# Masked attention over 6144 nodes: one GpSimd pass makes 32-bit mask codes, and GpSimd makes all low parts of v

**Trace summary.** The page is one execution under the profiler, slowest core; times in us unless marked ns, Lnnn a source line. Parts: engine busy times, 40 slices in busy tenths (PEclk is TensorE's granted clock), DMA queues, the critical chain, the costliest instruction groups (busy, mean ns, idle before and its releaser), DMA issues.

```text
span 922.5 us, 26099 instructions
## 1 busy us (share of the span) xinstructions
PE 906.1 (98%) x7566; PEld 659.9 (72%) x7566; DVE 814.5 (88%) x1626; ACT 744.0 (81%) x1468; POOL 705.6 (76%) x587
## 2 busy tenths in 40 slices
PE   7989999999999999999999999999999999999997
PEld 4466777777777777777777777777777777777776
DVE  6998889988998899889988998898889888988985
ACT  5987888888888888888888888888888888888885
POOL 5999878787778877887788778877887788788712
PEclk9999999999999999999999999999999999999999
DMA  9789999999999999999999999999999999999965
GB/s 343 232 224 257 279 267 278 257 287 266 286 278 267 272 273 273 267 272 273 276 273 267 269 274 274 275 260 276 276 268 265 276 274 278 260 270 269 278 105 100
DMA packets 360361, 242.46 MB, mean 263 GB/s; under 512 B 321808, under 2 KB 340368, under 8 KB 341904
## 3 DMA queue, kind: packets, MB, share of 16 engines
q1 hardware_dynamic: 353136, 238.87, 100.9%
q10 hardware_dynamic: 7200, 3.28, 1.5%
HBM read 160.50 MB, written 3.15 MB: 177 GB/s over the span
## 4 chain that ended last, share of the span: by engine, by line
PE 93%; DVE 2%; DMA 2%; SPq 2%; issue 1%; ACT 0%; DVEq 0%; ACTq 0%
PE ps_s L900 38%; PE ps_o L948 26%; PE ps_o L950 13%; PE ps_t L923 13%; DMA pT_dma<-split 2%; SPq L353 1%; PE ps_t L967 1%; DVE probs L695 1%; PE ps_s L977 1%; DMA nodes_raw<-in_L_gnn_input_dram 0%; DVE v L763 0%; DVE pT_lo L718 0%; DVE split L724 0%; PE ps_o L967 0%; DVE pT_hi L714 0%
## 5 line engine op out<-in xcount | busy, mean ns | idle before, releaser
L695 DVE CUSTOM_DVE_ANT_0 probs<-ps_s,absent 128x1024 f32<-128x1024 f32 x288 | 351.4, 1220 | 49.6 <-PE ps_s L900 42.8
L900 PE MATMUL ps_s<-yT_hi,hT 128*128 128x512 f16 x1152 | 389.2, 379 | 1.0 <-DVE chunk_max L695 0.9
L460 POOL TENSOR_SCALAR absent<-present 128x2048 bf16<-128x2048 bf16 x141 | 294.3, 2087 | 34.9 <-POOL present L451 34.3
L587 ACT ACTIVATE pT_hi<-ps_t 128x512 f16<-128x512 f32 x281 | 167.7, 597 | 156.0 <-PE ps_t L923 155.9
L451 POOL TENSOR_SCALAR present<-adj_i 128x2048 bf16<-128x2048 int32 x144 | 273.6, 1900 | 13.3 <-DMA adj_i<-in_adj_dram 13.3
L948 PE MATMUL ps_o<-v,pT_dma 128*128 128x256 f16 x1152 | 222.1, 273 | 5.2 <-DMA pT_dma<-split 2.9
L557 ACT ACTIVATE ps_t<-probs,neg_max,exp_scale 128x512 f32<-128x512 f32 x285 | 220.3, 773 | 2.6 <-DVE neg_max L705 1.2
L900 PE MATMUL ps_s<-yT_lo,hT 128*128 128x512 f16 x576 | 218.3, 379 | 0.0
L718 DVE TENSOR_TENSOR pT_lo<-ps_t,pT_hi 128x512 f16<-128x512 f32 x284 | 194.3, 684 | 21.8 <-ACT pT_hi L587 20.4
L948 PE MATMUL ps_o<-v,pT_hi 128*128 128x256 f16 x1152 | 205.9, 273 | 0.9 <-DVE pT_lo L718 0.8
L950 PE MATMUL ps_o<-v,pT_dma 128*128 128x128 f16 x1152 | 206.5, 220 | 0.0
(11 more groups left out here) (82 smaller groups left out, 508.8 us busy)
## 6 DMA issues: line engine op xcount, KB each, us to landing
adj_i<-in_adj_dram SPq DMA_DIRECT2D x144, 1024.0 KB, 5.3
pT_dma<-split SPq DMA_TRANSPOSE x288, 3.5
nodes_raw<-in_L_gnn_input_dram SPq DMA_DIRECT2D x6, 512.0 KB, 6.7
x_res<-in_x_dram SPq DMA_DIRECT2D x48, 64.0 KB, 3.9
out_dram<-fin ACTq DMA_DIRECT2D x48, 64.0 KB, 2.5
x_ln<-in_x_dram SPq DMA_DIRECT2D x46, 64.0 KB, 5.0
hT<-h_split SPq DMA_TRANSPOSE x45, 5.0
x_ln<-in_x_dram ACTq DMA_DIRECT2D x2, 64.0 KB, 3.0
```

Source lines behind the costliest of these rows:

```text
L460: nc.gpsimd.tensor_scalar(by_block(absent[:, c, :]), by_row(flags(s, c)), -ABSENT, ABSENT, ALU.mult, ALU.add).then_inc(absent_done, 1)
L587: nc.scalar.activation(pT_hi[:, p % BANKS, :], turn_area(k, at), ACT.Copy).then_inc(hi_done, 1)
L695: nc.vector.tensor_tensor_reduce(out=probs[:, s, j * SCORE:(j + 1) * SCORE], in0=ps_s[j % 2][:, :], in1=absent[:, c, part * SCORE:(part + ...
L900: made = nc.tensor.matmul(ps_s[j % 2][:, q * 512:(q + 1) * 512], hT[:, s, part, :], y[:, cols], start=(part == 0 and y is yT_hi), stop=(pa ...
```

**Old kernel.**

| what | value |
|---|---|
| time, median of 3 runs (lowest to highest) | 925.75 us (924.42 to 926.75) |
| time of the profiled execution: its span | 922.5 us |
| PE, DVE, ACT, POOL busy, of the span | 98%, 88%, 81%, 76% |
| share of the chain that ended last: PE, DVE, DMA | 93%, 2%, 2% |
| DVE mask, 128x1024, x288, mean of one | 1220 ns |
| DVE low part of v, 128x512, x3, mean of one | 1903 ns |
| ACT mask pass instead of GpSimd's, in time: start and length | 47.44 us, 2.23 us |
| first PE transpose of step 1 (step 0 is over) | 64.56 us |
| high parts of v on ACT: start of the first, length | 21.36 us, 1.57 us |
| first adjacency flags on POOL start | 15.16 us |

**Task.**

```python
h = jnp.maximum(_layernorm(x, axis=-1), 0.0)          # x: 6144 x 128 f32
anchor_adj = jnp.einsum('md,de,ne->mn', h, weight, nodes)   # 6144 x 6144
scores = jnp.where(adj > 0, anchor_adj, -2**32 + 1)   # adj: 6144 x 6144 int32, 0 or 1
atten = softmax(scores / 0.07, axis=1)
out = x + atten @ nodes                                # nodes: 6144 x 128 f32
```

**Patch.** GpSimd makes the mask in one pass from the int32 adjacency straight to a uint32 code: adj * (-2^40) + 2^39, stored saturated, which is 0 where the edge is present and the largest uint32 (about 2^32) where it is absent. The pass reads with a stride of four elements and writes in order. The codes have a buffer of their own, 4 bytes an element; the flags, the bf16 masks and the three passes of ScalarE are gone. The scale of h falls from 2^12 to 2^-3 (and that of y by its exponent), so that scores are small beside the code. The next load of an adjacency buffer now waits for the code, which itself waits until DVE has used the code before it. All four low parts of v are GpSimd's; the order of its work in the head is new. Four small tiles that only the head uses share the buffer of a turned tile.

```diff
-    H_SCALE = 2.0 ** 12
-    Y_TOP = 14
-    ABSENT = 2.0 ** 64
+    H_SCALE = 2.0 ** -3
+    Y_TOP = 3
+    PRESENT_STEP = -2.0 ** 40
+    ABSENT = 2.0 ** 39
...
-        absent = sb("absent", [P, CONVS, CONV], bf16)
-        present = sb("present", [P, 2, CONV], bf16)
+        codes = sb("codes", [P, CONVS, CONV], uint32)
...
             def early_adj(n):
-                sp.wait_ge(present_done, n + 1)
+                sp.wait_ge(coded, n + 1)
                 load_adj(n // CONVS + 1, n % CONVS)
...
-            def find_present(u, s, c):
+            def convert(u, c):
                 pool.wait_ge(adj_in[c], u * 16 + 16)
...
-                nc.gpsimd.tensor_scalar(flags(s, c), adj_i[:, c, :], 1.0, 0.0, ALU.min, ALU.max)\
-                    .then_inc(present_done, 1)
-
-            def make_absent(u, s, c, free):
-                pool.wait_ge(present_done, u * CONVS + c + 1)
-                if free:
+                if not (isinstance(u, int) and u == 0):
                     pool.wait_ge(masked, u * SCORES + (PER_CONV * (c + 1) - SCORES))
                 pool.sem_inc(pool_waited, 1)
-                nc.gpsimd.tensor_scalar(by_block(absent[:, c, :]), by_row(flags(s, c)), -ABSENT, ABSENT,
-                                        ALU.mult, ALU.add).then_inc(absent_done, 1)
+                nc.gpsimd.tensor_scalar(by_block(codes[:, c, :]), by_row(adj_i[:, c, :]), PRESENT_STEP, ABSENT,
+                                        ALU.mult, ALU.add).then_inc(coded, 1)
...
             for c in range(CONVS):
-                if c == 2:
-                    pool.wait_ge(absent_done, 1)
-                convert(0, 0, c, False)
-            pool.wait_ge(absent_done, 2)
-            find_present(1, 1, 0)
-            pool.wait_ge(absent_done, 3)
-            find_present(1, 1, 1)
-
-            make_absent(1, 1, 0, True)
+                convert(0, c)
             v_lo_pool(0)
-            pool.wait_ge(absent_done, 4)
-            find_present(1, 1, 2)
-            make_absent(1, 1, 2, True)
+            convert(1, 0)
+            v_lo_pool(1)
+            convert(1, 1)
+            convert(1, 2)
             make_h(2, 0)
-
-            find_present(2, 0, 0)
-            v_lo_pool(1)
-            find_present(2, 0, 1)
+            convert(2, 0)
             v_lo_pool(2)
+            convert(2, 1)
+            v_lo_pool(3)
...
-                    in0=ps_s[j % 2][:, :], in1=absent[:, c, part * SCORE:(part + 1) * SCORE],
+                    in0=ps_s[j % 2][:, :], in1=codes[:, c, part * SCORE:(part + 1) * SCORE],
...
-                    if at == 0 and z == 1:
-                        v_lo(FIRST_V_VECTOR + 1)
                     lo_p(t, CYCLE * z, at)
-                    if at == 0 and z == 1:
-                        v_lo(FIRST_V_VECTOR + 2)
...
             def product(t, par, k, at):
                 if at == 0:
-                    part = k // PART_TURNS
-                    if part in V_POOL:
-                        pe.wait_ge(v_lo_pool_done, V_POOL.index(part) + 1)
-                    else:
-                        pe.wait_ge(v_lo_done, k - FIRST_V_VECTOR + 1)
+                    pe.wait_ge(v_lo_pool_done, k // PART_TURNS + 1)
```

More of the change, by code:

```diff
@@ L21, in gnn_masked_attention_kernel @@
     fp32 = mybir.dt.float32
-    bf16 = mybir.dt.bfloat16
     fp16 = mybir.dt.float16
     int32 = mybir.dt.int32
+    uint32 = mybir.dt.uint32
     ALU = mybir.AluOpType
@@ L81, in gnn_masked_attention_kernel @@
     H_TENSOR = 3
-    V_POOL = (0, 2, 3)
-    V_VECTOR = (1,)
-    FIRST_V_VECTOR = V_VECTOR[0] * (TURNS // PARTS)
     HEAD = 3
@@ L132, in gnn_masked_attention_kernel @@
         ident = sb("ident", [P, P], fp32)
-        w = sb("w", [P, D], fp32)
-        wT = sb("wT", [P, D], fp32)
         minus_half = sb("minus_half", [P, 1], fp32)
-        absent_top = sb("absent_top", [P, 1], fp32)
         stats = sb("stats", [P, 2, 6], fp32)
@@ L166, in gnn_masked_attention_kernel @@
         exp_scale = sb("exp_scale", [P, 1], fp32)
-        spread_w = sb("spread_w", [P, P], fp32)
-        spread_nodes = sb("spread_nodes", [P, P], fp32)
+        head_only = pT_dma[:, D_HALVES - 1, :, :].rearrange("p b n -> p (b n)").bitcast(fp32)
+        w, wT, spread_w, spread_nodes = [head_only[:, i * P:(i + 1) * P] for i in range(4)]
         nodesT = probs[:, 1, :]
@@ L188, in gnn_masked_attention_kernel @@
         half_done = sem("half_done")
[L189 to L192, removed]
+        coded = sem("coded")
         stats_done = sem("stats_done")
@@ L226, in gnn_masked_attention_kernel @@
         v_hi_done = sem("v_hi_done")
-        v_lo_done = sem("v_lo_done")
         v_scaled = sem("v_scaled")
@@ L362, in next_adj @@
                     if has(at, 3):
-                        sp.wait_ge(present_done, t * CONVS + (2 * CONVS + c + 1))
+                        sp.wait_ge(coded, t * CONVS + (2 * CONVS + c + 1))
                         load_adj(t + 3, c)
@@ L399, in _ @@
             nc.gpsimd.memset(minus_half[:, :], -0.5).then_inc(half_done, 1)
-            nc.gpsimd.memset(absent_top[:, :], ABSENT).then_inc(top_set, 1)
             pool.wait_ge(ident_zero, 1)
@@ L436, in split_h, with v_lo_pool @@
                     .then_inc(h_split_done, 1)
-            def flags(s, c):
-                return present[:, (s + c) % 2, :]
-            def find_present(u, s, c):
+            def convert(u, c):
                 pool.wait_ge(adj_in[c], u * 16 + 16)
[L444 to L450, removed]
-                nc.gpsimd.tensor_scalar(flags(s, c), adj_i[:, c, :], 1.0, 0.0, ALU.min, ALU.max)\
-                    .then_inc(present_done, 1)
-            def make_absent(u, s, c, free):
-                pool.wait_ge(present_done, u * CONVS + c + 1)
-                if free:
+                if not (isinstance(u, int) and u == 0):
                     pool.wait_ge(masked, u * SCORES + (PER_CONV * (c + 1) - SCORES))
                 pool.sem_inc(pool_waited, 1)
-                nc.gpsimd.tensor_scalar(by_block(absent[:, c, :]), by_row(flags(s, c)), -ABSENT, ABSENT,
-                                        ALU.mult, ALU.add).then_inc(absent_done, 1)
[L463 to L469, removed]
+                nc.gpsimd.tensor_scalar(by_block(codes[:, c, :]), by_row(adj_i[:, c, :]), PRESENT_STEP, ABSENT,
+                                        ALU.mult, ALU.add).then_inc(coded, 1)
+            def v_lo_pool(i):
                 blocks = slice(i * PART, (i + 1) * PART)
@@ L474, in v_lo_pool @@
                                         ALU.mult, ALU.mult).then_inc(v_scaled, 1)
-                pool.wait_ge(v_scaled, n + 1)
+                pool.wait_ge(v_scaled, i + 1)
                 nc.gpsimd.tensor_tensor(v[:, blocks, 1, :], nodes_raw[:, blocks, :], v[:, blocks, 0, :], ALU.subtract)\
@@ L518, in step @@
                     if at != 0:
-                        convert(t + 2, par, 1, True)
+                        convert(t + 2, 1)
                 if has(at, 3):
@@ L523, in step @@
                 if has(at, 2):
-                    convert(t + 2, par, 2, True)
+                    convert(t + 2, 2)
                 if has(at, 3):
-                    convert(t + 3, 1 - par, 0, True)
+                    convert(t + 3, 0)
                 if at == LAST - 1:
@@ L593, in y_hi @@
                                      scale=y_scale).then_inc(y_hi_done, 1)
[L595 to L600, removed]
             for u in range(2):
@@ L617, in _ @@
                     v_hi((k - 5) // 2)
-            act.wait_ge(top_set, 1)
-            early_absent(1, 1)
             for g in range(2):
@@ L633, in step @@
                 for z in range(CYCLES):
-                    if at == 0 and z > 0:
-                        early_absent(2, z - 1)
                     hi_p(t, CYCLE * z, at)
@@ L685, in mask @@
                 c = j // PER_CONV
[L686 to L689, removed]
-                else:
-                    dve.wait_ge(absent_done, u * CONVS + (c - 2))
+                dve.wait_ge(coded, u * CONVS + (c + 1))
                 dve.wait_ge(scores_made, u * SCORES + (j + 1))
@@ L756, in y_lo @@
                     .then_inc(y_lo_done, 1)
[L758 to L765, removed]
             def y_scales():
@@ L882, in step @@
                                 invert_sum(t, par)
-                            if at == 0 and z == 0:
-                                v_lo(FIRST_V_VECTOR)
             steps(dve, step)
```

**Outcome.** Run time went up by 1.0%.

| | before | after |
|---|---|---|
| time, median (lowest to highest) | 925.19 us (924.42 to 926.75) | 934.75 us (933.74 to 935.81) |
| ratio, 95% interval | | 1.010 (1.0086 to 1.0114) |
| span of the profiled execution | 922.5 us | 932.7 us |

The change made the kernel 9.6 us slower. The first view is the busy time by stretch of the kernel after, for the two stretches of the earlier trace rows and the two that follow step 0.

A forecast was written before the change was run, and what follows sets the result against it. PE was taken to bound the steady stretch (0 us gained), so the gain lay in step 0: 1.48 + 2.31 + 0.8 - 0.5 - 0.6 = 3.5 us, from 925.75 to 922.2 us, range 919.8 to 926.0.

The forecast's parts named there:

- the length of the one code pass: GpSimd's 144 conversions: one pass of 1900 ns goes from each, leaving one of about 2100 ns, estimated from 2087 ns.
- GpSimd's saving: Head: GpSimd saves about 1.9 us on each of its first eight conversions, against 1.84 + 3.11 us more for v.
- The end points that the prediction laid out for the four parts of v: Head, GpSimd's line from 15.16 us: the four low parts of v end near 29, 36, 49 and 56 us.
- The end of step 0: Step 0 should end near 60 us instead of 64.56.
- the chain that VectorE's pieces leave: Step 0: two pieces of v's low parts, 1.48 and 2.31 us, leave VectorE and so the chain.
- The half-clock products: Step 0, on PE: about 0.8 us of products at half clock would be saved.
- The wait in step 1: Step 1: turned h and next transposes queue behind a load awaiting tile 2's code, made about 61 us; costs 0.6 us.
- The steady stretch: Stretch with PE busy 200.00 of 200 us: GpSimd only becomes idle, 0 us gained.
- The other side: VectorE's mask: 32-bit operand adds 0.4 us to each of six masks per tile, about 945 us; chance of slower 0.13.

**Why the prediction was wrong.**

The forecast was 922.2 us, 3.5 us faster, within 919.8 to 926.0 us. The kernel took 934.75 us against 925.19, 9.6 us slower.

**The step that failed: the length of the one code pass.** The prediction put it at about 2.1 us, from the strided pass of 2087 ns in the kernel before. That pass read bf16, so its step of four elements is 8 bytes; the new pass reads int32 with the same step of four elements, 16 bytes. It took 3982 ns. The prediction carried over the number of elements, and not the bytes. Runs that changed nothing but this pass, or it and the type of its codes, settle it: read in order it took 1899 ns and the kernel 919.37 us; with a step of two elements, 8 bytes, 2106 ns and 919.95 us; with f32 or bf16 codes instead of saturated uint32, but the 16-byte step, 3982 and 3969 ns and 935.21 and 934.48 us. The main cause of the measured outcome is therefore the read step of 16 bytes: it adds 2.08 us to each pass against reading in order. With it alone taken away (and with it the reordering, so the mask meets the wrong columns) the changed kernel runs 15.4 us faster than as it was made, 6.2 us faster than the kernel before (925.57 us beside it). With the long pass the merged pass saves nothing, and the work that GpSimd was given from ScalarE and VectorE is left as pure loss.

The Trainium skill, page "GPSIMD Engine Reference", section "7. Performance pitfalls for Q7 kernels", puts the limit at a read step of 8 bytes and says that an int32 step above two elements passes it. The runs agree with that place, 2106 ns at 8 bytes and 3982 ns at 16, and no step between them was run. That section's price is about half as much again per element; here it was 1.9 to 2.1 times, and the measurement decides. The Trainium skill, page "SBUF — State Buffer", section "Door 1: The DMA port swizzle", says that up to four f32 elements can be stepped over for free; the 3982 ns of a step of four int32 elements, of the same size, differ from that, and here too the measurement decides.

**GpSimd's saving.** The prediction had GpSimd save about 1.9 us on each of its first eight conversions of the adjacency into masks. It saved nothing: 3982 ns replace 1900 + 2087 ns. The reading was wrong for three of the eight as well: in the kernel before, ScalarE made their second pass, so GpSimd had spent only 1900 ns on each, and one pass of 2.1 us would have saved nothing there either. The end points that the prediction laid out for the four parts of v, near 29, 36, 49 and 56 us, do not rest on that reading: with a step of 8 bytes they were 27.0, 33.8, 47.1 and 53.9 us. What GpSimd was given was real: the three mask passes of ScalarE, and one more part of v, 1.55 + 3.11 us. GpSimd had been busy 18.99 of 20 us from 40 to 60 us already, so this lengthened its line: its last part of v ended at 67.70 us, where the prediction had about 56 and the kernel before 59.06. With the pass read in order it ended at 52.82 us.

**The wait that the prediction did not name.** The prediction reckoned step 0 by the ends of the parts of v. With the long pass PE stood still first, and longest, for something else: 5.32 us for a mask of tile 1, whose code GpSimd finished at about 44.2 us and whose pass ScalarE had begun at 32.53 us before, and 2.53 us for turned probabilities, which stand in the sync queue behind a load that waits for the same code. The wait for the last part of v was 1.39 us. With the pass read in order PE waited 0.27 and 0.50 us at the first two places, so both waits hang on the length of the pass.

How much of the 9.6 us each of the two transfers costs is open: with part 1 of v given back to VectorE alone the kernel took 933.43 us, 1.3 us less, and no run gave ScalarE its passes back.

**The end of step 0.** It was forecast near 60 us, from the chain that VectorE's pieces leave. With the pass at 3.98 us step 1 started at 71.04 us; with the pass read in order it started at 59.53 us, and with a step of 8 bytes, a pass of the forecast length, at 59.15 us, against 64.40 us before. That last kernel took 919.95 us beside 923.72 us of the kernel before, 3.8 us less where 3.5 were forecast, with one time each. So the reasoning on the chain was right for a pass of the forecast length, and the condition was what failed. The half-clock products that the prediction took off were gone too under that condition: from 40 to 60 us the granted clock was 1.00 with the pass read in order, against 0.91 before and 0.74 after.

**The wait in step 1.** The prediction gave 0.6 us for a turned h and transposes that queue behind a load that waits for a code. With a pass of the forecast length (the step of 8 bytes) the size is about right: PE is 5.25 us ahead of the kernel before at the start of step 1 and 4.70 us at its fourth group of transposes, and it waits for turned probabilities, not for h. With the long pass the mechanism is the same and the size was too small: the load was released at 75.14 us instead of about 61, and the scores of tile 3 waited until 80.75 us. Of the 10.0 us by which PE was late behind this wait, 3.4 us were added after the start of step 1.

**The steady stretch.** Nothing was expected there, and nothing came: PE busy 200.00 of 200 us in both. GpSimd was forecast to become idle there, and did not, with 158.55 us of 200 for 158.72; reading in order brings it to 88.95 us, because a pass then takes 1899 ns. Since PE sets the pace, neither matters to the time.

**The other side.** The strongest way to a slower kernel was put as a slower mask on VectorE, from its 4-byte operand. It did not come: 1221 ns for 1220. The slowing came from GpSimd in the head, whose line the prediction had laid out with the short pass alone.

**What to carry to other kernels.**

When a pass is merged with another, or its type is widened, carry its price over by the bytes of its step, not by the elements: on GpSimd 2048 elements took 1.90 us in order, 2.09 to 2.11 us with a step of 8 bytes and 3.98 us with 16, whatever type was written. An engine that has slack in the steady stretch can be the critical one in the head, and its busy time does not tell: from 40 to 60 us GpSimd was busy 19.31 of 20 us with the long pass and 18.95 with the short one, and only the first held PE up. Before it is given the work of others, lay out its own line with the time at which each result is needed, the masks as well as v. And a wait that is moved to a later event also holds what stands behind it in an in-order queue.

**What the runs showed of the hardware that was not expected.**

- GpSimd's tensor_scalar can pay on the write side as well: 3859 ns for 128x2048 when it reads in order and writes 4-byte elements 512 bytes apart in runs of 4, 1899 ns when both sides are in order. Whether the distance or the short run costs it isn't shown.
- The output's type costs it nothing beside the 16-byte read step: uint32 with saturation 3982 ns, f32 3982 ns, bf16 3969 ns.
- VectorE's operation with both inputs in SBUF did not get through beside a GpSimd instruction. With part 1 of v back on VectorE, its three equal pieces of 128x512 took 0.89, 1.26 and 3.75 us in one execution, and each ended 0.54 to 0.56 us after the end of the GpSimd instruction inside which it had begun; the three pieces of the kernel before, at 45.45, 49.77 and 52.68 us, ended 0.53 to 0.55 us after. The GpSimd instruction that came next was longer too: 4.29 us for a code pass instead of 3.98, 1.98 and 2.00 us for scaling passes instead of 1.55. The mask, with one input in PSUM, kept its mean of 1220 ns. So such a piece costs what is left of GpSimd's pass, and a longer pass makes it dearer; that is read from these six pieces, and no run isolates it. The Trainium skill, page "GPSIMD Engine Reference", section "1. Specifications", names contention between the two engines for VectorE's instructions with two inputs in SBUF; the trace agrees, and in this execution the longest piece took four times the shortest.
